# New orders of the steps on every engine, and two constant products a pass instead of five

**Profile.** How to read it: one execution, slowest core, us unless ns; L and a number is a source line. 1 busy time by engine, 2 the same in 40 slices (tenths; PEclk the granted TensorE clock), 3 DMA queues, 4 the chain that set the end, 5 groups by cost and what they waited for, 6 DMA issues and landing times.

```text
span 575.4 us, 13879 instructions
## 1 busy us (share of the span) xinstructions
PE 485.2 (84%) x4732; PEld 381.8 (66%) x4732; DVE 351.9 (61%) x1449; ACT 344.4 (60%) x1097; POOL 175.5 (31%) x285
## 2 busy tenths in 40 slices
PE   8647888799879879869887966879999997999995
PEld 4424564576566467457556645658888996999994
DVE  2588778768768958876877898974246431111111
ACT  1478698789788968977977896764234310111110
POOL 4412511602602432251260252623123531222222
PEclk9875899989889889898988966779999998999999
DMA  9200360100010010029920000230489541693221
GB/s 294 60 6 1 131 219 1 48 12 1 2 47 10 2 48 12 0 57 320 307 59 2 10 1 2 86 97 10 158 283 322 140 110 40 183 310 57 38 38 20
DMA packets 38216, 50.99 MB, mean 89 GB/s; under 512 B 3936, under 2 KB 31840, under 8 KB 38144
## 3 DMA queue, kind: packets, MB, share of 16 engines
q1 hardware_dynamic: 20560, 21.38, 12.8%
q10 hardware_dynamic: 12800, 19.60, 10.1%
q0 software_dynamic: 4784, 9.12, 6.8%
HBM read 34.35 MB, written 15.74 MB: 87 GB/s over the span
## 4 chain that ended last, share of the span: by engine, by line
PE 44%; ACT 18%; DVE 16%; POOL 12%; issue 6%; DMA 1%; POOLq 0%; SPq 0%; DVEq 0%; ACTq 0%
ACT junk L745 13%; PE bank L1271 8%; PE bank L1281 7%; PE bank L585 4%; POOL guess L1005 4%; PE bank L566 4%; PE bank L1425 4%; DVE st_scores L881 3%; ACT scores L680 3%; PE bank L517 2%; PE bank L536 2%; DVE junk L897 2%; POOL a L1041 2%; PE bank L1436 2%; PE bank L551 2%
## 5 line engine op out<-in xcount | busy, mean ns | idle before, releaser
L745 ACT ACTIVATE junk<-scores,u_it 128x256 bf16<-128x256 f32 x415 | 204.8, 499 | 29.3 <-POOL u_it L1009 14.8
L897 DVE SCALAR_TENSOR_TENSOR junk<-scores,u_it,blank 128x256 bf16<-128x256 f32 x225 | 98.5, 491 | 0.0
L745 ACT ACTIVATION_READ_ACCUMULATOR junk<-scores,u_it 128x1 f32 x415 | 79.3, 191 | 0.0
L1287 ACT ACTIVATE scores<-bank 128x512 f32<-128x512 f32 x24 | 14.3, 597 | 78.3 <-PE bank L1271 78.3
L1055 PE MATMUL bank<-wk,ident 128*128 128x512 f32 x60 | 41.2, 816 | 9.6 <-ACT scores L680 9.6
L881 DVE BATCH_NORM_STATS2 st_scores<-scores 128x6 f32<-128x256 f32 x128 | 43.2, 410 | 9.2 <-ACT scores L680 9.2
L1036 POOL TENSOR_TENSOR e<-a,mx 128x1024 f32<-128x1024 f32 x8 | 15.2, 1900 | 92.1 <-DVE mx L853 92.1
L1323 POOL DMA_INDIRECT out<-xn,token x12 | 18.6, 1552 | 74.8 <-DVE xn L1316 74.8
L435 POOL TENSOR_SCALAR ve<-mv 128x1 f32<-128x1 f32 x24 | 4.9, 204 | 118.9 <-DVE mv L429 118.2
L566 PE MATMUL bank<-aT,vz 128*32 128x64 f32 x1024 | 36.1, 224 | 3.0 <-DVE aT L821 2.6
L536 PE MATMUL bank<-q_bd,kT 32*128 32x128 f32 x512 | 24.3, 340 | 16.6 <-ACT aT L688 13.2
(11 more groups left out here) (195 smaller groups left out, 1035.1 us busy)
## 6 DMA issues: line engine op xcount, KB each, us to landing
lists<-blank SPq DMA_DIRECT2D x1, 9540.0 KB, 36.6
ctxT<-in_ctxT SPq DMA_DIRECT2D x8, 512.0 KB, 4.3
wup<-in_upT ACTq DMA_DIRECT2D x4, 1024.0 KB, 5.1
wdn<-in_downT ACTq DMA_DIRECT2D x4, 1024.0 KB, 8.6
wup<-in_upT POOLq DMA_DIRECT2D x2, 1024.0 KB, 9.1
wdn<-in_downT POOLq DMA_DIRECT2D x2, 1024.0 KB, 12.2
scores<-in_upT ACTq DMA_DIRECT2D x2, 1024.0 KB, 5.5
scores<-in_downT ACTq DMA_DIRECT2D x2, 1024.0 KB, 8.4
```

Of the source, the lines that this page charges most:

```text
L745: last = act.activation(junk[:, b, j, :], s_sb[i][:, b, j, :], ACT.Relu, bias=u_it[:, it, b, j:j + 1], accum_out=f_it[:, it, b, j:j + 1])
L897: last = dve.scalar_tensor_tensor(out=junk[:, b, j, :], in0=s_sb[i][:, b, j, :], scalar=u_it[:, it, b, j:j + 1], in1=zeros, op0=ALU.add, o ...
```

**Timings so far.**

| what | value |
|---|---|
| median of 3 runs | 572.0 us (569.64 to 575.1) |
| the profiled execution: its time, its span | 577.32 us, 575.4 us |
| busy TensorE, VectorE, ScalarE, GpSimd | 485.2, 351.9, 344.4, 175.5 us |
| mean granted clock of TensorE (1 is full speed) | 0.912 |
| constant products (L1055), two records each, 30 of them | 41.2 us in all |
| chain that ended last, by engine | PE 44%, ACT 18%, DVE 16%, POOL 12%, issue 6% |

**Task.**

```python
def reference(x, ctx_1024, ...):          # x: 16 x 64 x 256, ctx: 16 x 256 x 256, float32
    x = x + xattn(layernorm(x), ctx_1024, ctx_1024)   # 16 heads of 16, sparsemax over 256 keys
    x = x + attn(layernorm(x))                         # 16 heads, window of 7, latent product on k and v
    x = x + ffn(layernorm(x))                          # 8 experts, the best 2 of each token, gelu, 256 -> 1024 -> 256
    return x

def sparsemax(x):
    x = x - max(x)
    zs = sort_descending(x)
    cssv = cumsum(zs) - 1.0
    k = sum(zs > cssv / arange(1, L + 1))
    tau = cssv[k - 1] / k
    return clip(x - tau, 0)
```

**Patch.** The lists of HEAD, ORDER and DRAIN are given new orders on all four engines, and the border of a steady pass is drawn elsewhere: `latent`, `windows` and `scores1` of TensorE now stand at the start of a pass with a "+". Of the five constant products of a pass, `warm_scores3`, `warm_flag2`, `warm_flag3` and `warm_windows` go, `warm_flag1` stays, and `warm_norm` is new, between `weights0` and `again1`. VectorE's `v0` moves from the start of a pass to the end of the sums before it; on TensorE `v0` moves ahead of `turn2`. GpSimd's `router` (the copy of x3) moves from the start of the next pass to the end of its own, and its memsets and `xb` of tile 0 move behind the first starting values. A second `listed`, the same as the one that stands above it, changes nothing. The lists of DRAIN are shown by their first lines.

```diff
--- before.py
+++ after.py
@@ -76,36 +76,36 @@
 HEAD = {
     "PE": """
         F:stats:0 F:norm:0 F:queries:0 F:keys0:0 F:keys1:0 F:scores0:0 F:scores1:0 F:scores2:0 F:scores3:0 F:stats:1 F:v0:0
-        F:v1:0 F:norm:1 F:queries:1 F:keys0:1 F:keys1:1 F:scores0:1 F:scores1:1""",
+        F:warm_norm:1 F:v1:0 F:norm:1 F:queries:1 F:keys0:1 F:keys1:1 F:scores0:1""",
     "ACT": """
         F:stats:0 F:norm:0 F:keys0:0 F:keys1:0 F:scores0:0 F:scores1:0 F:scores2:0 F:scores3:0 M:sums00:0 M:sums01:0
-        M:sums02:0 F:stats:1 F:norm:1 M:sums10:0 M:sums11:0 M:sums12:0 M:sums20:0 M:sums21:0 M:sums22:0 F:keys0:1 F:keys1:1
-        M:sums30:0 F:scores0:1 F:scores1:1 M:sums31:0 M:sums32:0 F:scores2:1 F:scores3:1""",
+        M:sums02:0 F:stats:1 M:sums10:0 M:sums11:0 F:norm:1 M:sums12:0 M:sums20:0 M:sums21:0 M:sums22:0 F:keys0:1 F:keys1:1
+        F:scores0:1 F:scores1:1 M:sums30:0 M:sums31:0 F:scores2:1 M:sums32:0""",
     "DVE": """
-        F:stats:0 F:norm:0 F:queries:0 F:start0a:0 F:start0b:0 F:start1a:0 F:start1b:0 F:v0:0 F:stats:1 M:sums00:0 F:norm:1
-        M:sums01:0 M:sums02:0 M:update0:0 F:v1:0 M:sums10:0 M:sums11:0 M:sums12:0 F:queries:1 M:update1:0 M:sums20:0
-        M:sums21:0 M:sums22:0 M:update2:0 M:sums30:0 M:sums31:0 M:sums32:0 F:start0a:1 F:start0b:1 M:update3:0 F:start1a:1
-        F:start1b:1 M:sums40:0 M:sums41:0 M:sums42:0 M:update4:0 M:general:0""",
+        F:stats:0 F:norm:0 F:queries:0 F:start0a:0 F:start0b:0 F:start1a:0 F:start1b:0 F:stats:1 M:sums00:0 M:sums01:0
+        M:sums02:0 M:update0:0 M:sums10:0 M:sums11:0 F:norm:1 F:v0:0 F:v1:0 M:sums12:0 M:update1:0 M:sums20:0 M:sums21:0
+        F:queries:1 M:sums22:0 M:update2:0 M:sums30:0 M:sums31:0 F:start0a:1 F:start0b:1 M:sums32:0 M:update3:0 M:sums40:0
+        M:sums41:0 M:sums42:0 F:start1a:1 M:update4:0 M:general:0 F:start1b:1 F:v0:1""",
     "POOL": """
-        F:stats:0 F:xb:0 F:start0:0 F:start1:0 F:stats:1 F:xb:1""",
+        F:stats:0 F:start0:0 F:start1:0 F:stats:1 F:xb:0""",
 }
 
 ORDER = {
     "PE": """
-        F:scores2+ F:warm_scores3+ F:scores3+ F:stats C:logits+ B:warm_flag1 B:warm_flag2 B:warm_flag3 C:turn2 F:v0+
-        C:attend2a C:attend2b B:flag B:again0 F:v1+ B:tau B:weights0 F:norm B:again1 B:weights1 F:queries B:attend C:proj
-        B:out F:keys0 F:keys1 B:norm2 C:router B:qkv F:scores0 F:scores1 B:latent B:warm_windows B:windows""",
+        B:latent+ B:windows+ F:scores1+ F:scores2+ F:scores3+ C:logits+ B:warm_flag1 F:v0+ F:stats C:turn2 C:attend2a
+        C:attend2b B:flag F:v1+ B:again0 B:tau B:weights0 F:warm_norm B:again1 F:norm B:weights1 F:queries C:proj B:attend
+        B:out F:keys0 F:keys1 C:router B:norm2 B:qkv F:scores0""",
     "ACT": """
-        M:sums40+ M:sums41+ M:sums42+ C:turn2 C:attend2 M:sums00 M:sums01 M:sums02 F:stats B:weights0 F:norm M:sums10
-        B:weights1 M:sums11 M:sums12 B:attend M:sums20 M:sums21 M:sums22 B:norm2 F:keys0 F:keys1 C:router M:sums30 B:qkv
-        B:latent F:scores0 F:scores1 M:sums31 M:sums32 F:scores2 F:scores3 B:exp2""",
+        B:exp2+ F:scores3+ M:sums40+ M:sums41+ M:sums42+ C:turn2 M:sums00 C:attend2 M:sums01 B:weights0 M:sums02 F:stats
+        F:norm M:sums10 B:weights1 M:sums11 M:sums12 B:attend M:sums20 M:sums21 M:sums22 B:norm2 C:router F:keys0 F:keys1
+        M:sums30 B:qkv F:scores0 B:latent M:sums31 F:scores1 F:scores2 M:sums32""",
     "DVE": """
-        F:v0+ F:stats B:check B:tau M:sums00 F:norm B:weights0 M:sums01 M:sums02 M:update0 F:v1+ B:weights1 M:sums10
-        M:sums11 M:sums12 F:queries M:update1 C:proj B:out M:sums20 C:norm3 B:norm2 M:sums21 M:sums22 M:update2 B:qkv
-        M:sums30 M:sums31 B:latent M:sums32 B:windows F:start0a F:start0b M:update3 B:sum2 C:logits F:start1a F:start1b
-        M:sums40 M:sums41 M:sums42 M:update4 M:general""",
+        F:stats B:check B:tau M:sums00 F:norm B:weights0 M:sums01 M:sums02 M:update0 F:v1+ M:sums10 B:weights1 F:queries
+        C:proj M:sums11 M:sums12 M:update1 M:sums20 B:out M:sums21 C:norm3 B:norm2 M:sums22 M:update2 B:qkv M:sums30
+        M:sums31 B:latent F:start0a B:windows M:sums32 C:logits F:start0b M:update3 B:sum2 F:start1a F:start1b M:sums40
+        M:sums41 M:sums42 F:v0 M:update4 M:general""",
     "POOL": """
-        C:router+ F:start0+ F:start1+ F:stats C:logits+ C:proj B:out F:xb B:windows B:sum2""",
+        C:logits+ B:windows+ B:sum2+ F:start0+ F:start1+ F:stats C:proj B:out C:router F:xb+""",
 }
 ORDER = {engine: [tuple(x.split(":")) for x in text.split()] for engine, text in ORDER.items()}
 HEAD_PASSES = 2
@@ -113,39 +113,39 @@
 
 DRAIN = {
     "PE": """
-        F:scores2:7 F:scores3:7 C:logits:4 F:v0:7 C:turn2:5 F:v1:7 C:attend2a:5 C:attend2b:5 B:flag:6 B:again0:6 B:tau:6
-        B:weights0:6 R:rank:0 B:again1:6 B:weights1:6 C:proj:5 B:attend:6 B:out:6 C:router:5 B:norm2:6 B:qkv:6 E:turn:0
-        C:logits:5 B:latent:6 E:turn:1 E:up0:0 E:up1:0 B:windows:6 E:up2:0 E:up3:0 B:flag:7 E:down0:0 E:down1:0 E:down2:0
...
+        B:latent:5 B:windows:5 F:scores1:7 F:scores2:7 F:scores3:7 C:logits:4 F:v0:7 C:turn2:5 F:v1:7 B:flag:6 C:attend2a:5
+        C:attend2b:5 B:again0:6 B:tau:6 B:weights0:6 R:rank:0 B:again1:6 B:weights1:6 C:proj:5 B:attend:6 B:out:6 B:norm2:6
+        C:router:5 B:qkv:6 E:turn:0 B:latent:6 E:turn:1 C:logits:5 E:up0:0 E:up1:0 B:windows:6 E:up2:0 B:flag:7 E:up3:0
...
@@ -191,8 +196,7 @@
     return WHERE[name, t][1] + 1
 
 
-WARM = {"warm_scores3": ("s7", 1), "warm_flag1": ("fl", 1), "warm_flag2": ("fl", 1), "warm_flag3": ("fl", 1),
-        "warm_windows": ("l0", 1), "warm_norm": ("xnT", 1)}
+WARM = {"warm_flag1": ("fl", 1), "warm_norm": ("xnT", 1)}
 
 FIRST_ZEROS = 4
 STARTS = 4
```

More of the change, by code:

```diff
@@ L115 @@
     "PE": """
-        F:scores2:7 F:scores3:7 C:logits:4 F:v0:7 C:turn2:5 F:v1:7 C:attend2a:5 C:attend2b:5 B:flag:6 B:again0:6 B:tau:6
-        B:weights0:6 R:rank:0 B:again1:6 B:weights1:6 C:proj:5 B:attend:6 B:out:6 C:router:5 B:norm2:6 B:qkv:6 E:turn:0
-        C:logits:5 B:latent:6 E:turn:1 E:up0:0 E:up1:0 B:windows:6 E:up2:0 E:up3:0 B:flag:7 E:down0:0 E:down1:0 E:down2:0
-        E:turn:2 B:again0:7 B:tau:7 E:down3:0 B:weights0:7 E:up0:1 E:up1:1 C:turn2:6 E:up2:1 B:again1:7 E:up3:1
-        B:weights1:7 E:down0:1 C:attend2a:6 C:attend2b:6 B:attend:7 C:proj:6 B:out:7 E:down1:1 E:down2:1 E:down3:1
@@ L121 @@
[L121 to L125, removed]
@@ L126 @@
-        E:up1:7 E:up2:7 E:up3:7 E:down0:7 E:down1:7 E:down2:7 E:down3:7""",
-    "ACT": """
[L128 to L134, removed]
@@ L135 @@
-    "DVE": """
[L136 to L143, removed]
+        B:latent:5 B:windows:5 F:scores1:7 F:scores2:7 F:scores3:7 C:logits:4 F:v0:7 C:turn2:5 F:v1:7 B:flag:6 C:attend2a:5
@@ new lines @@
+        C:attend2b:5 B:again0:6 B:tau:6 B:weights0:6 R:rank:0 B:again1:6 B:weights1:6 C:proj:5 B:attend:6 B:out:6 B:norm2:6
+        C:router:5 B:qkv:6 E:turn:0 B:latent:6 E:turn:1 C:logits:5 E:up0:0 E:up1:0 B:windows:6 E:up2:0 B:flag:7 E:up3:0
+        E:down0:0 E:down1:0 E:down2:0 E:down3:0 B:again0:7 B:tau:7 E:up0:1 E:up1:1 E:up2:1 B:weights0:7 E:up3:1 C:turn2:6
+        E:down0:1 B:again1:7 B:weights1:7 E:turn:2 E:down1:1 C:attend2a:6 C:attend2b:6 B:attend:7 C:proj:6 B:out:7 E:up0:2
+        E:up1:2 E:down2:1 E:down3:1 B:norm2:7 C:router:6 B:qkv:7 E:up2:2 B:latent:7 C:logits:6 E:up3:2 B:windows:7
@@ new lines @@
+        E:down0:2 E:turn:3 E:down1:2 E:down2:2 E:down3:2 E:up0:3 E:up1:3 E:up2:3 E:up3:3 E:down0:3 E:down1:3 C:turn2:7
+        E:down2:3 R:rank:1 C:attend2a:7 C:attend2b:7 E:down3:3 E:turn:4 C:proj:7 E:up0:4 E:up1:4 E:up2:4 E:up3:4 E:down0:4
+        E:turn:5 C:router:7 E:down1:4 C:logits:7 E:down2:4 E:down3:4 E:turn:6 E:up0:5 E:up1:5 E:up2:5 E:up3:5 E:down0:5
+        R:rank:2 E:up0:6 E:up1:6 E:up2:6 E:down1:5 E:down2:5 E:down3:5 E:up3:6 E:down0:6 E:turn:7 E:down1:6 E:down2:6
+        E:down3:6 E:up0:7 E:up1:7 E:up2:7 E:up3:7 E:down0:7 E:down1:7 E:down2:7 E:down3:7""",
@@ new lines @@
+    "ACT": """
+        B:exp2:5 F:scores3:7 M:sums40:6 M:sums41:6 M:sums42:6 C:turn2:5 C:attend2:5 R:exp:0 M:sums00:7 M:sums01:7
+        B:weights0:6 M:sums02:7 M:sums10:7 M:sums11:7 B:weights1:6 M:sums12:7 M:sums20:7 M:sums21:7 M:sums22:7 B:attend:6
+        M:sums30:7 M:sums31:7 M:sums32:7 B:norm2:6 M:sums40:7 C:router:5 B:qkv:6 M:sums41:7 M:sums42:7 B:latent:6 E:gelu0:0
+        E:gelu1:0 B:exp2:6 E:gelu0:1 B:weights0:7 C:turn2:6 E:load:2 E:gelu1:1 B:weights1:7 C:attend2:6 B:attend:7
+        B:norm2:7 E:load:3 E:gelu0:2 C:router:6 B:qkv:7 B:latent:7 E:gelu1:2 E:load:4 E:load:5 R:exp:1 B:exp2:7 E:gelu0:3
+        E:load:6 E:load:7 E:gelu1:3 C:turn2:7 C:attend2:7 E:gelu0:4 E:gelu1:4 C:router:7 R:exp:2 E:gelu0:5 E:gelu1:5
+        E:gelu0:6 E:gelu1:6 E:gelu0:7 E:gelu1:7""",
@@ new lines @@
+    "DVE": """
+        M:sums00:7 B:check:6 R:greatest:0 B:tau:6 R:choose:0 F:v1:7 B:weights0:6 M:sums01:7 M:sums02:7 M:update0:7
+        R:place:0 M:sums10:7 M:sums11:7 M:sums12:7 B:weights1:6 M:update1:7 C:proj:5 M:sums20:7 M:sums21:7 M:sums22:7
```

(12 more changed lines are left out.)

**After the run.** Run time went up by 2.4%.

The changed kernel takes 585.1 us (median of 4 runs, 581.84 to 589.37) against 570.9 us of the kernel before beside it: ratio 1.024, 95% interval 1.0148 to 1.0332, so 14 us slower. The profiled execution of the changed kernel took 586.88 us with a span of 583.2 us. Ratios are of fast runs: one execution of 596.52 us, of the last experiment, was in a slower state and is left out of its ratio.

What follows compares the result with a forecast made beforehand. A loop of waits through all engines, 47.8 us a pass, was taken as the bound; 0.9 us in each of six passes (5 us) plus 1 us from head and drain took 572.0 to 566 us, range 555 to 577.

Steps and rivals of the forecast that it cites:

- Head and drain: Steps before and after the steady passes, where only orders change: 1 us gained together.
- The constant product in the wait of `again1`: Steady pass, TensorE: filling the 2.65 us wait, if it holds the clock, returns 0.9 us a pass, plus 0.4 on `weights1`.
- GpSimd's copy of x3: Steady pass: the copy leaves the path between softmax weights and starting values, giving back 0.34 us.
- 0.9 us a pass: Steady passes: a little over half of the 1.6 us gains taken as real, 5 us in six passes.
- Removing three of the five: TensorE, steady pass: the constant products feed nothing, so removal returns only what blocks real work, which is little.
- The strongest other side: Ahead of softmax transposes: TensorE idles some 3 us more, clock stays low, 1.5 us lost in six passes, 581 us.

Runs made afterwards that it cites:

- the last experiment: The changed kernel with VectorE's score statistics of tile 1 (start1a, start1b) moved back ahead of the last sums of tile 0; 590.5 us, ratio 1.0275.

**Why the prediction was wrong.**

The prediction was 566 us, faster with a chance of 0.50; the kernel became 14 us slower, a side that had 0.18.

The main cause is the new order of the head, the steps ahead of the steady passes and the first such pass. Put alone into the old kernel it cost 7.5 us (579.9 us beside 572.39, ratio 1.0155, interval 1.0097 to 1.0213), and with the old head put back the changed kernel came to 577.69 us beside 574.33 (ratio 1.0065 in place of 1.024). In the profiles the first attention products come 62.1 us behind the first scores in place of 57.7. These 4.4 us are a sum: the flag of tile 0 comes 0.5 us later, behind a threshold that is 1.2 us later; from the flag to the turn of the thresholds it is 1.6 us more, as `v1` stands ahead of `again0` and takes 2.84 us; and from there to the attention products 2.3 us more, where ScalarE and VectorE evict behind the sums that wait for the starting values of tile 1. This is read from the traces, and no single one of these was shown to be it. With the old lists of the head alone, and the first pass new, the changed kernel took 578.02 us (ratio 1.0113), so the larger part seems to lie in the lists. With the statistics of tile 1 alone moved back, the kernel took 590.5 us (ratio 1.0275). With the new head alone the profile makes 2.2 of these us good by the second attention products, so the runs' 7.5 us are not all found in it.

The prediction's steps, one by one:

- "Head and drain, where only orders change, I put at 1 us gained together." This is the step that failed. The head alone costs 7.5 us, by the runs; the old order of the drain gives some 2 us back by the ratios (1.0207 with it, 1.024 without), which is not clear of noise. The head was put aside without reading a row of it, though in the head there is only one tile, or two, in work, and each engine's place in a list is soon a wait of another.
- The constant product in the wait of `again1` holds the clock and returns 0.9 us there. That happened: `again1` takes 1.17 us in place of 2.09, and from the softmax transposes to the next attention products a pass is 16.9 us in place of 18.6.
- GpSimd's copy of x3, 0.34 us, was to leave the path between the softmax weights and the starting values. It left its place, and 0.05 us came of it: 6.31 us from the start of the weights to the first starting values in place of 6.36, as a later step of GpSimd takes 0.49 us in place of 0.21.
- Of all this, 0.9 us a pass was to remain, 5 us in six passes. 0.2 to 0.3 us did, the second size that was wrong: from the attention products to the transposes a pass now takes 30.7 us in place of 29.2, and the passes are 47.6 us against 47.8. The trace shows how: TensorE idles 3.27 us, the granted clock falls to the lower level (0.50, so 1.2 GHz of 2.4), and `v0`, moved ahead of the transposes, takes 3.62 us in place of 1.89, while the weights to be transposed have been ready for 2.2 us. The Trainium skill (TensorE: Matmul & The Clock Gate, Part 1: The HAM clock gate) says that the lower level is the resting state and that work releases it; the rows agree, with 0.50 behind the idle stretch and 1.00 behind `v0` and the transposes. No run moved `v0` alone, so this is read from the trace and not tried.
- "Removing three of the five gives back only what stands in the way of real work." In the old orders taking them out costs: 583.13 us beside 574.33, ratio 1.0119. Its profile has passes as long as before, but for one of 52.1 us with a stop of 3.56 us of TensorE in it, and 5.2 us more behind tile 5; so there it is not the passes that need the products. In the new orders putting them back costs as well: 595.6 us, ratio 1.0391, with passes of 49.3 to 51.0 us.
- The strongest other side, TensorE idling more ahead of the transposes and 1.5 us lost per pass, had the place and the size right (29.2 to 30.7 us), the size in part by luck. TensorE does not stand idle until the transposes, and the clock does not stay low through the scores: the 1.5 us are `v0` at the lower clock ahead of them, and from 253 us on the clock is 1.00. The loss was outweighed within each pass by the gain behind it, and the kernel was slower mainly for another reason.

With the old head put back 0.65% stay, 3.7 us. In the profiles 4.2 us are lost behind the attention products of tile 5, and the order of the drain is not the reason: with the old drain the kernel still took 585.87 us (ratio 1.0207). Part of it in the profile is a stop of 2.27 us of TensorE inside the last attention products; with the stop cut to 0.82 us the total stayed (ratio 1.0194), the time coming back as lower clock and waits further on. In the profiles the 4 us go with the constant products that were taken out: the kernel before with all its old orders and two products a pass takes 268.6 us behind tile 5, and the eight profiled kernels with so few products 267.1 to 270.7, in place of 263.4. By what way they cost it, beside the stop, is open.

**What to carry to other kernels.**

Of a new order for a whole pipeline, cost its head first: there one tile is in work, and a delay reaches the first result; here the steady passes behind made good a part of it in a profile, and the runs were 7.5 us slower all the same. In the steady passes follow a gain round the whole loop to where it started; here 1.7 us were won in one half and 1.5 us lost in the other. And a set of constant products on TensorE is to be tried anew with each order of steps: in each of the two orders here the other one's set was the slower.

**What the runs showed of the hardware.**

TensorE stopped for 1.86 to 2.46 us at the same place of its instruction stream, ahead of record 7361 of the trace, in six kernels with different orders, for 1.10 us there in a seventh with more constant products, and for 3.56 us ahead of record 4545 in the old orders with two constant products a pass, where the DMA share was 1.12 of the core's engines. In all these places it was inside the attention products, which issue 256 records in 4.4 us. With 72 instructions without work added ahead of it, the stop shrank to 0.82 us. The Trainium skill (Runtime: NRT & Kernel Launch, Instruction fetch mechanics) says that an engine's instructions come by DMA in blocks of 256 while it runs, and that crossing a border is mostly hidden. By that rule, the distance of 11 x 256 records between the two places agrees. That the crossing is hidden holds in the kernel before, where the same record lies inside the same products, and not in the kernels that stop. This row of the changed kernel's page (queue, kind: packets, MB, share) has the blocks, 0.59 MB in 36 packets, 16 KB each:

```profile
q8 instruction: 36, 0.59, 0.4%
```

The times of these packets fit a block that lands late. Where TensorE stopped, one began 2.4 to 2.6 us ahead of the record at which it went on, and took 1.0 to 1.1 us; in the two kernels that did not stop, the last one had begun some 5.6 us ahead of it. Busy queues may be why it comes late: in the changed kernel the DMA share was 1.07 in the 2.7 us ahead of the packet, in the kernel before 0.45 in the 2 us in which its packet began. This is inferred from times and positions; no run moved the other transfers.
